# Transpositions of the last tile's x1 ahead of all passes of the scores

### What does this kernel compute?

```python
x1 = x + softmax(scale * (layernorm(x) @ Wq) @ (context @ Wk).T) @ (context @ Wv) @ Wo + bo   # per head
xf = layernorm(x1)
shared = square(relu(xf @ Ws1)) @ Ws2
routed = ...   # experts, weighted by trunc(softmax of the top 2), which is 0 or 1
out = x1 + shared + routed
```

### What was edited?

In the step of TensorE for tiles 2 to 13, the two transpositions of x1 of tile t-1 stand directly behind the five transpositions of the probabilities of tile t, ahead of all twelve passes of the scores. Before, the three passes of the first half and first chunk of the scores stood between them. Tile 1 and tiles 14 and 15 keep their order, and so do all other engines.

```diff
             def step(t, par):
                 transposes(t, par)
                 if isinstance(t, int) and t == 1:
                     pe.wait_ge(ulastlo_ready, 1)
                     scores(t + 2, par, ((1, 0),))
                     transposes_x1(t, par)
                     scores(t + 2, par, ((1, 1),))
                 else:
-                    scores(t + 2, par, ((0, 0),))
                     transposes_x1(t, par)
-                    scores(t + 2, par, ((0, 1), (1, 0), (1, 1)))
+                    scores(t + 2, par)
                 ffn(t, par)
                 attention(t, par)
```

### What does the profiler show before the change?

One profiled execution on the slowest core, in us unless ns is written; L12 is line 12 of the kernel. 1 busy time (PEld: TensorE's weight loads), 2 busy tenths in 40 slices (PEclk: granted clock), 3 DMA queues, 4 the chain that ended last, 5 costly groups with the idle time before them and its releaser, 6 DMA issues.

```text
span 114.3 us, 3001 instructions
## 1 busy us (share of the span) xinstructions
PE 107.2 (94%) x827; PEld 102.6 (90%) x827; DVE 93.1 (81%) x311; ACT 80.4 (70%) x336; POOL 66.0 (58%) x106
## 2 busy tenths in 40 slices
PE   6998999999999899999999999999999999999920
PEld 6997999899998799999999999999999999999510
DVE  1039888468889899999999999999999999898630
ACT  4007926995937979797886979697887979884400
POOL 2005825956371965775677577757657882479050
PEclk9999999999999999999999999999999999999997
DMA  3999999950000020041005002200500040022340
GB/s 90 300 306 395 429 380 408 414 232 6 0 6 0 0 92 3 6 147 37 0 0 184 0 0 89 95 0 0 184 0 0 30 153 0 3 92 92 129 146 6
DMA packets 6392, 12.72 MB, mean 111 GB/s; under 512 B 624, under 2 KB 3184, under 8 KB 6256
## 3 DMA queue, kind: packets, MB, share of 16 engines
q1 hardware_dynamic: 6096, 12.36, 29.7%
q10 hardware_dynamic: 288, 0.26, 0.7%
HBM read 8.42 MB, written 2.10 MB: 92 GB/s over the span
## 4 chain that ended last, share of the span: by engine, by line
PE 77%; POOL 6%; DVE 5%; issue 4%; ACT 4%; POOLq 1%; ACTq 0%; DVEq 0%
PE s_ps L422 7%; PE s_ps L424 7%; PE s_ps L423 7%; PE o_ps L422 6%; PE o_ps L423 6%; PE o_ps L424 6%; PE g_ps L483 6%; PE f_ps L500 4%; PE f_ps L554 4%; PE o_ps L493 3%; POOL rstd L855 3%; PE s_ps L391 3%; PE s_ps L416 2%; PE g_ps L436 2%; DVE pt_lo L939 1%
## 5 line engine op out<-in xcount | busy, mean ns | idle before, releaser
L676 ACT ACTIVATE probs<-s_ps,neg_max,rstd 128x77 f32<-128x77 f32 x112 | 42.8, 439 | 7.6 <-DVE neg_max L914 7.6
L804 POOL TENSOR_TENSOR probs<-probs,recip 128x308 f32<-128x308 f32 x27 | 19.1, 706 | 21.3 <-DVE recip L920 21.2
L422 PE MATMUL o_ps<-u_hi,pt_hi 128*128 128x256 f32 (+1 forms) x80 | 23.8, 297 | 0.0
L676 ACT ACTIVATION_READ_ACCUMULATOR probs<-s_ps,neg_max,rstd 128x1 f32 x112 | 22.6, 202 | 0.0
L424 PE MATMUL o_ps<-u_lo,pt_hi 128*128 128x256 f32 (+1 forms) x80 | 22.4, 280 | 0.0
L423 PE MATMUL o_ps<-u_hi,pt_lo 128*128 128x256 f32 (+1 forms) x80 | 22.4, 280 | 0.0
L422 PE MATMUL s_ps<-a_hi,xt_hi 128*128 128x308 f32 x64 | 22.0, 344 | 0.0
L424 PE MATMUL s_ps<-a_lo,xt_hi 128*128 128x308 f32 x64 | 19.5, 304 | 0.0
L423 PE MATMUL s_ps<-a_hi,xt_lo 128*128 128x308 f32 x64 | 19.4, 303 | 0.0
L422 PEld LDWEIGHTS o_ps<-u_hi,pt_hi 128*128 128x128 f32 (+1 forms) x80 | 15.1, 188 | 0.1
L423 PEld LDWEIGHTS o_ps<-u_hi,pt_lo 128*128 128x128 f32 (+1 forms) x80 | 15.1, 189 | 0.0
(11 more groups left out here) (172 smaller groups left out, 253.5 us busy)
## 6 DMA issues: line engine op xcount, KB each, us to landing
xt_sb<-in_xt_p SPq DMA_DIRECT2D x4, 512.0 KB, 12.2
x_sb<-in_x_p SPq DMA_DIRECT2D x4, 512.0 KB, 13.0
x_sb<-x_tr SPq DMA_DIRECT2D x7, 256.0 KB, 2.4
out<-y_sb SPq DMA_DIRECT2D x6, 256.0 KB, 2.3
wqt_sb<-in_wq_p SPq DMA_DIRECT2D x4, 256.0 KB, 6.0
wo_sb<-in_wo_p SPq DMA_DIRECT2D x1, 1024.0 KB, 10.1
wk_sb<-in_wk_p SPq DMA_DIRECT2D x1, 512.0 KB, 3.8
wv_sb<-in_wv_p SPq DMA_DIRECT2D x1, 512.0 KB, 8.2
```

Of the source, the lines that this page charges most:

```text
L422: pe.matmul(out_ap, hi, rhs_hi, start=first, stop=False)
L676: e = act.activation(probs_of(t)[:, par, h * TK:(h + 1) * TK], s_ps[:, 2 * par + half, (h - half * H // 2) * TK:(h - half * H // 2 + 1) * TK],
L804: pool.tensor_tensor(rows, rows, recip[:, par, hs].unsqueeze(2).broadcast_to([P, H // 2, TK]), ALU.mult).then_inc(probs_ready, 1)
```

### How fast was the old version?

| what | value |
|---|---|
| time, median of 3 runs | 116.31 us (116.25 to 116.41) |
| time of the profiled execution | 116.1 us |
| its span in the profile | 114.3 us |
| TensorE matmuls busy | 107.2 us, 94% of the span |
| TensorE weight loads busy | 102.6 us, 90% |
| VectorE busy | 93.1 us, 81% |
| ScalarE busy | 80.4 us, 70% |
| GpSimd busy | 66.0 us, 58% |
| mean granted TensorE clock | 0.994 of full speed |

### Did it help?

Slower: a run takes 2.2% more time than it did.

| | before | after |
|---|---|---|
| time, median | 116.28 us (116.00 to 116.41) | 118.71 us (118.13 to 119.11) |
| ratio | | 1.0222, 95% interval 1.0182 to 1.0262 |
| span of the profiled execution | 114.3 us | 117.2 us |
| TensorE, from the first transposition of tile 2 to that of tile 14 | 61.91 us (37.20 to 99.11) | 64.58 us (37.54 to 102.12) |
| the rest of that span | 52.39 us | 52.62 us |

The change makes the kernel 2.2% slower (1.8 to 2.6%). The loss lies in the loop that it touches: 64.58 - 61.91 = 2.67 us, more than the 2.43 us between the medians. The ratios of the experiments are to executions of the kernel before that ran along with them, with a median of 116.14 us.

What follows compares the result with a forecast made beforehand. TensorE was taken to set the loop's pace, with VectorE nearly as full; 0.14 to 0.21 us a tile and 0.42 us on the first add 2.0 to 2.7 us, partly lost in the tail: 118.5 us, 117.5 to 119.9.

Steps and rivals of the forecast that it cites:

- the main wait: TensorE in the loop over tiles 2 to 13: three passes, 0.42 us, covered the wait for x1 and go behind the pair.
- VectorE's lateness: Loop over tiles 2 to 13: VectorE, nearly as full as TensorE, delays x1, making a tile 5.28 us, 0.21 us more.
- the floor: TensorE in the loop: a tile takes at least 4.52 + 0.69 = 5.21 us, 0.14 us more than before.
- x1 won't be there earlier: Loop: VectorE begins x1 at 58.80, needs 0.41 us, done at 59.21, just before the pair's old place at 59.28.
- VectorE's own chain: Loop, one tile's transpositions to the next tile's pair: 6.04 us, plus 4.52, is 10.56 us for two tiles, 5.28 each.
- The first tile of the loop loses the full 0.42 us: Tile 2: all three passes moved behind the pair, 3 x 0.14 us, count as loss.
- 2.0 to 2.7 us over twelve tiles: Tiles 2 to 13: sum of 0.14 to 0.21 us a tile and the full 0.42 us on the first.
- the last tile's share: End of the loop: its loss partly vanishes in the tail, which hangs on ScalarE and VectorE; no size given.
- The copy of x1 gains nothing: ScalarE in the loop: it copies the probabilities first, so the earlier pair brings the copy of x1 no gain.

### Why was the prediction right?

It forecast 118.5 us within 117.5 to 119.9, and 118.71 us were measured (1.0222 of before, 1.0182 to 1.0262). The direction, the main wait and the sum held. One step failed: VectorE's lateness is not what makes the steady tile longer than the floor. The other terms were a little small.

The main cause, shown: TensorE stands idle behind the transpositions of the probabilities until VectorE has written x1 from the product of the attention, and the three passes of the scores that filled this time now come after it. TensorE's weight loads for the two transpositions of x1 (the pair) waited for x1 twice in the kernel before, 0.6 us in all, and 12 times after the change, 3.8 us in all. When one pass of the scores was repeated in that place, 1.7 us of additional TensorE work in all, the kernel took 118.74 us where it took 118.71 without. When one pass was moved there instead, so that it was gone from behind the pair, the kernel took 117.09 us, and the loop was 1.27 us shorter.

- *x1 won't be there earlier, so the pair can't use its earlier place.* Right in the main. In the steady tiles the pair started 0.68 or 0.82 us after the first transposition, before 0.97 and, in every other tile, 1.03 us. That wins 0.25 us on the mean, while the work behind the pair grew from 4.10 to 4.55 us. The difference is the loss of 0.20 us a tile.
- *A tile takes at least 5.21 us: 4.52 us behind the pair, and 0.69 us up to it.* Right in kind, mis-sized by 0.04 us: behind the first tile of the loop the work behind the pair measured 4.54 to 4.57 us, and the shorter step of two took 5.25 us.
- *VectorE's own chain from one tile to the next makes it 5.28 us on the mean, 0.07 us above that floor.* This is the step that failed, though its number was near (5.31 us, 42.45 us for the eight steps from tile 4). With x1 moved ahead of the cast of the squares, so that VectorE waited for the product in each tile, the kernel took 117.90 us, and the mean of these steps only fell to 5.29 us: VectorE's lateness was worth 0.015 us of a steady tile. What holds the steady tile is the way from the product through the writing of x1 (0.42 us) to the pair. Even with VectorE waiting, the pair started 0.68 us after the first transposition in one tile and 0.77 in the next; why 0.77 stays open. That 5.28 came so near is in part luck: the chain was counted from a first transposition at 53.24 us, reckoned back by a mean step, and the trace has it at 53.13, by which the same sum gives (6.15 + 4.52) / 2 = 5.33 us. Nor was VectorE late by its own work alone: in ten of the loop's twelve tiles after the change, x1 began within 0.01 us of the end of GpSimd's addition for the next tile's residual. In every other steady tile that was 0.19 us behind the product; in the others it was 0.04 us behind it, and the product is enough to account for that: in the last tile of the loop the addition ended 0.16 us earlier, and the pair still started 0.68 us after the first transposition. No run moved the addition.
- *The first tile of the loop loses the full 0.42 us.* It lost 0.49 us (6.33 against 5.84). There VectorE's lateness is the cause, as x1 began 1.08 us behind the product: with x1 ahead of the cast the same step took 5.60 us.
- *2.0 to 2.7 us over twelve tiles.* The loop lost 2.67 us, at the upper end, and the medians differ by 2.43 us. That the last tile's share vanishes in the tail can't be read from single executions: what stands outside the loop varied by more.
- *The copy of x1 gains nothing, as ScalarE copies the probabilities first.* Right as to the order: after the change that copy begins at 55.79, behind the copy of the probabilities (55.19, 0.70 us long). It did come a little sooner, 1.35 us after the first transposition where it was 1.39 to 1.55 before, but TensorE waits for it in neither kernel.

TensorE's busy share would not have told any of this: from 37 to 102 us its matmuls count as busy for 64.66 us before and 63.73 us after, of 65. The Trainium skill, page "Perfetto Trace Analysis", section "Identifying the Most-Contended Engine", says that the busy share of matmuls is not a good measure of how close a kernel is to its roofline, since they are pipelined, and points to the weight loads. The trace agrees: the busy time of the weight loads in that stretch fell from 62.90 to 60.80 us, and the waits show on them.

### What carries over to other kernels?

Work that stands between a producer on another engine and its consumer is not in the way: it may be the cover of a wait. Before moving a dependent step forward, look whether its input is there at the new place; if it isn't, the whole of the cover goes behind the wait, and only the time by which the step starts sooner comes back (here 0.25 us of 0.45 a tile). Two quick tests tell an exposed wait from real work: repeat an instruction inside the supposed wait (it should cost nothing: here 118.74 us against 118.71), and move one there from behind it (it should gain its own length: here 1.27 of 1.68 us, as x1 came later in every other tile).

### What did the runs show of the hardware?

A VectorE instruction counted as busy may be held by GpSimd. Three rows each of the kernel before, and of the kernel after with x1 ahead of the cast, in the first tile of its loop:

```profile
58.02 0.78 POOL L808 TENSOR_TENSOR xb_sb<-x_sb,bo_sb 128x256 f32<-128x256 f32 x1
...
58.31 0.57 DVE L961 CAST h_hi<-h 128x128 fp32r<-128x128 f32 x1
...
58.80 0.41 DVE L953 TENSOR_TENSOR x_tr<-o_ps,xb_sb 128x256 f32<-128x256 f32 x1
...
38.12 0.78 POOL L807 TENSOR_TENSOR xb_sb<-x_sb,bo_sb 128x256 f32<-128x256 f32 x1
...
38.23 0.41 DVE L952 TENSOR_TENSOR x_tr<-o_ps,xb_sb 128x256 f32<-128x256 f32 x1
...
38.56 0.42 DVE L960 CAST h_hi<-h 128x128 fp32r<-128x128 f32 x1
```

The cast of the squares, 128 x 128 from float32 to float32r, took 0.57 us beside GpSimd's residual addition (after the change 54.29 to 54.86, the addition from 54.01 to 54.79), and x1 behind it began at 54.79; the same held in the kernel before (addition 58.02 to 58.80, x1 at 58.80). Moved behind x1, it took 0.42 us in the first tile of the loop, where the addition still ran until 38.90, and 0.21 or 0.22 us in the others, where the addition had ended or ended as the cast began. The 0.42 us cast, and in the loops of the kernel before and the kernel after all twelve casts of each, ended 0.07 to 0.09 us after the addition. No data joins the two: the addition is for the next tile. With the cast moved, VectorE's busy time from 37 to 102 us fell from 61.15 us (206 instructions) to 56.43 us (207 instructions). The Trainium skill, page "SBUF — State Buffer", section "Who interferes with whom", says that VectorE and GpSimd share a pair of SBUF ports, that a cast can enter a two-port mode, which contends with GpSimd, and that the one that issues first has the pair for its whole instruction while the other blocks fully. These durations agree with that, though no run here measured the port itself.
